# Expert dynamics on tokens sorted by their two groups of experts: two products a tile in place of four pairs and masks

## What was changed

The router becomes a routing phase. It puts each token into one of eight classes by its two experts, counts the classes, and gives every token a row in an order sorted by class, each class padded to whole tiles: 40 tiles in place of 32. In a class both slots need one 128-row group of two experts each, out of eight groups (four pairs as before, four crossed). Per token a row of 272 numbers holds the features, 12 numbers that choose the bias rows, two weights and the token's number, and the residual sum. GpSimd scatters all rows to DRAM by 32 indirect DMAs, and they are loaded back sorted, before the first step. A tile's first-layer weights come by a DMA for each tile and slot with an address from a register; second-layer weights and biases stay in SBUF and are addressed by register. The biases of the hidden layer come by a product with 12 rows, which also drives the unused half to -1e9. A step has two group products a tile and slot where it had four pairs, and no masks. There are 5 rounds, unrolled. The softplus is max(b, ln(1 + exp(min(b, 40)))). VectorE's order in a step is rewritten: on the second iteration the sums over the three sets and the velocity's term stand ahead of the wait for Ln. A finished chunk is written by four indirect DMAs. The zeros under both sorted buffers are stored in the query phase, in pieces of 512 and 544 bytes, and no longer in the load phase.

```diff
+SORTED = 40
+CROSS = (0, 1, 4, 5)
+GROUPS = ((0, 0, 0, 1, 1, 2, 4, 6), (1, 2, 3, 2, 3, 3, 5, 7))
+KINDS = 12
+META = 16
+ROW = P + META + P
+OFFSET = 2 * TOKENS
+CLAMP = 40.0
+MASKED = -1e9
...
-            for t in range(0, PADDED, R):
-                sp.dma_start(clear[t * P:(t + R) * P, :].rearrange("(p a) c -> p (a c)", p=P), blank[:, :]
-                             ).then_inc(cleared, 16)
-            sp.wait_ge(cleared, 16 * (PADDED // R))
...
+                for to in clear:
+                    n = to.shape[1] // 2 if to.shape[1] > P else P
+                    cells = to.rearrange("(p a) (b c) -> p (a b) c", p=P, c=n)
+                    sp.dma_start(cells, k.zeros[:, 0:2 * n].bitcast(FP32).unsqueeze(1).to_broadcast([P, cells.shape[1], n])
+                                 ).then_inc(cleared, 16)
+                sp.wait_ge(cleared, 16 * len(clear))
...
+                    for n, e in enumerate(CROSS):
+                        load(sp, we[:, PAIRS + n, kt, :].rearrange("p (e h) -> p e h", h=EH),
+                             d["L1_ffn_expert_w1"][e:e + 3:2, rows, :].rearrange("e p h -> p e h"))
...
+                sp.dma_start(g.w1rows, we[:, :, :, :].rearrange("p g k h -> p (g k h)")).then_inc(w1_stored, 16)
+                sp.wait_ge(w1_stored, 16)
...
+                    nc.vector.tensor_tensor(xs[:, :, P + META:ROW], tiles_of(k.x, i), xs[:, :, 0:P], ALU.add).then_inc(xr_ready, 1)
...
+                nc.vector.tensor_tensor(oh[:, :, :], over_e(cls[:, :]), rank8, ALU.is_equal).then_inc(oh_ready, 1)
...
+                c.link(nc.vector.tensor_reduce(pos[:, :], key[:, :, :], AXX, ALU.add))
+                c.link(nc.vector.tensor_copy(g.pos[:, :], pos[:, :]))
...
+    ROUNDS = SORTED // (2 * CT)
...
+                sp.wait_ge(m["scattered"], 16 * TILES)
+                for c in range(2 * ROUNDS):
+                    sp.dma_start(g.sorted[:, chunk(c), :], sorted_rows(c, slice(0, P + META))).then_inc(sorted_loaded[c], 16)
...
+                    for t in range(CT):
+                        for s in range(2):
+                            sp.dma_start(w1[c % 2][:, t, s, :], g.w1rows[:, bass.ds(group[t * 2 + s] * (2 * P), 2 * P)]
+                                         ).then_inc(w1_loaded[c % 2], 16)
...
+                    for t in range(CT):
+                        pool.indirect_dma_start(out=rows, out_offset=bass.IndirectOffsetOnAxis(
+                            ap=ids[:, c * CT + t:c * CT + t + 1], axis=0), in_=xx[u][:, t * P:(t + 1) * P], in_offset=None,
+                            bounds_check=TOKENS - 1, oob_is_err=False).then_inc(stored[u], 16)
...
+                for t in range(TILES):
+                    pool.indirect_dma_start(out=g.rows, out_offset=bass.IndirectOffsetOnAxis(ap=g.pos[:, t:t + 1], axis=0),
+                                            in_=g.stage[:, t, :], in_offset=None).then_inc(m["scattered"], 16)
...
-            def masks_of(pe, o, q, u):
-                for s in range(2):
-                    wait(pe, m["masked"], o * 8 + q * 2 + s - 1)
-                    nc.tensor.matmul(MB[s][:, :], g.sel[:, (s * PAIRS + q) * P:(s * PAIRS + q + 1) * P],
-                                     ohT[u][0:2 * E, :], start=True, stop=True).then_inc(m["mask_done"], 1)
...
+                    group = groups_of(c)
...
+                    def expert_hidden(s):
+                        h = h_use[i, n, s]
+                        hb = bank_of(h)
+                        if it == 0 and s == 0:
+                            pe.wait_ge(w1_loaded[u], 16 * 2 * CT * (i + 1))
                         wait(pe, m["hid_ready"], h - 1)
-                        for kt, x in enumerate(moving):
-                            if kt and q == 0:
-                                pe.wait_ge(m["z_read"], z + 2)
-                            last = nc.tensor.matmul(hb[:, :], weights[:, kt, :], x,
-                                                    start=kt == 0, stop=kt == len(moving) - 1)
+                        for t in range(CT):
+                            cols = slice(t * P, (t + 1) * P)
+                            nc.tensor.matmul(hb[:, cols], g.b1flat[s][:, bass.ds(group[t * 2 + s] * P, P)], kT[0:KINDS, cols],
+                                             start=True, stop=False)
+                            for kt, x in enumerate(moving):
+                                if kt and s == 0 and t == 0:
+                                    pe.wait_ge(m["z_read"], z_use["vel", i, u] + 1)
+                                last = nc.tensor.matmul(hb[:, cols], w1[u][:, t, s, kt * P:(kt + 1) * P], x[:, cols],
+                                                        start=False, stop=kt == len(moving) - 1)
                         last.then_inc(m["hid_done"], 1)
...
-                    for q in range(PAIRS):
-                        hidden(q, g.w1[:, :, q * P:(q + 1) * P])
-                        if q == 0 and after_first_hidden:
-                            after_first_hidden()
-                        if q == 1 and n == 0:
-                            pe.wait_ge(m["z_read"], z_index(i, "onehot") + 1)
-                        if q >= 1:
-                            masks_of(pe, o, q - 1, u)
-                    hidden(4, g.w1s)
-                    masks_of(pe, o, PAIRS - 1, u)
-                    pe.wait_ge(m["hid_ready"], step_hidden(i, n, STEP_H - 1)[0] + 1)
+                    expert_hidden(0)
+                    if after_first_hidden:
+                        after_first_hidden()
+                    expert_hidden(1)
+                    h = h_use[i, n, 2]
+                    wait(pe, m["hid_ready"], h - 1)
+                    for kt, x in enumerate(moving):
+                        last = nc.tensor.matmul(bank_of(h)[:, :], g.w1s[:, kt, :], x[:, :], start=kt == 0,
+                                                stop=kt == len(moving) - 1)
+                    last.then_inc(m["hid_done"], 1)
+                    if n >= 2 and i < LAST:
+                        prepare((i + 1) * 2 + u)
                     for t in range(CT):
                         cols = slice(t * P, (t + 1) * P)
                         for s in range(3):
-                            wait(pe, m["ctrl_read"], o * 12 + t * 3 + s - 2)
-                            if s == 0:
-                                last = nc.tensor.matmul(CB[s][:, c0:CTRL + 1], g.hs[u][:, cols], g.w2s[:, c0:],
-                                                        start=True, stop=True)
+                            x = t * 3 + s
+                            cb = CB[x % 4]
+                            wait(pe, m["ctrl_read"], o * SETS + x - 3)
+                            if t == 0:
+                                pe.wait_ge(m["hid_ready"], h_use[i, n, s] + 1)
+                            if s == 2:
+                                last = nc.tensor.matmul(cb[:, c0:CTRL + 1], g.hs[u][:, cols], g.w2s[:, c0:], start=True, stop=True)
                             else:
-                                nc.tensor.matmul(CB[s][:, c0:CTRL], ohT[u][:, cols], g.b2[:, s - 1, c0:],
-                                                 start=True, stop=False)
-                                if t == 0 and s == 1:
-                                    pe.wait_ge(m["masked"], o * 8 + 8)
-                                for q in range(PAIRS):
-                                    last = nc.tensor.matmul(CB[s][:, c0:CTRL], hm[u][:, s - 1, q, cols],
-                                                            g.w2[:, q, c0:], start=False, stop=q == PAIRS - 1)
+                                at = bass.ds(group[t * 2 + s] * CTRL + c0, CTRL - c0)
+                                nc.tensor.matmul(cb[:, c0:CTRL], kT[0:KINDS, cols], g.b2flat[s][:, at], start=True, stop=False)
+                                last = nc.tensor.matmul(cb[:, c0:CTRL], hp[u][:, s, cols], g.w2flat[:, at], start=False, stop=True)
                             last.then_inc(m["ctrl_done"], 1)
-                            if (t, s) == (CT - 1, 1) and not (isinstance(o, int) and o == 0):
-                                pe.wait_ge(m["state_ready"], o)
-                                transposed(ahead(i, n), state[1 - u])
+                    if o:
+                        pe.wait_ge(m["state_ready"], o)
+                        transposed(z_use[("state",) + ahead(i, n)], state[1 - u])
...
-                    nc.vector.scalar_tensor_tensor(out=L[:, :, :], in0=bb[u][:, :, :], scalar=-1.0, in1=bb[u][:, :, :],
-                                                   op0=ALU.mult, op1=ALU.min).then_inc(m["absb_ready"], 1)
-
-                def mask(o, u, hid_base):
-                    for q in range(PAIRS):
-                        for s in range(2):
-                            dve.wait_ge(m["mask_done"], o * 8 + q * 2 + s + 1)
-                            if s == 0:
-                                dve.wait_ge(m["hid_ready"], hid_base + q + 1)
```

(196 more changed lines are left out.)

472 lines of the change are left out of this document (267 added, 205 removed).

## What the kernel has to compute

```python
E, K, H, ITERS = (8, 2, 64, 2); DT = 0.1; C = 2 * D      # D = 128
logits = _gelu(xf @ router_w1 + router_b1) @ router_w2 + router_b2
topk_p, topk_i = jax.lax.top_k(softmax(logits), K)       # then normalised: flat_w, flat_idx
v, integrated = zeros_like(xf), xf
for _ in range(ITERS):
    ctx = concatenate([integrated, v], -1)
    shared_ctrl = _gelu(ctx @ shared_w1 + shared_b1) @ shared_w2 + shared_b2   # 64 hidden, 384 out
    x_sh, v_sh = _inl(shared_ctrl, integrated, v, mu)
    ctrl = the same two layers with each token's expert, for both of its experts
    x_r, v_r = _inl(ctrl, x_e, v_e, mu), weighted by flat_w and summed over the two
    x_next, v_next = sw * shared + (1 - sw) * routed
    halt = sigmoid(_gelu(integrated @ halt_w1 + halt_b1) @ halt_w2 + halt_b2)
    integrated, v = integrated + halt * (x_next - integrated), v + halt * (v_next - v)
out = xf + integration_weight * (_gelu(integrated @ refine_w1 + refine_b1) @ refine_w2 + refine_b2)

def _inl(ctrl, xs, vs, mu):
    a, b, g = split(ctrl, 3)
    v_next = sigmoid(a) * vs - softplus(b) * (xs - mu)
    return xs + DT * sigmoid(g) * v_next, v_next
```

## Where the time went without the edit

| what | value |
|---|---|
| median of 3 runs | 1702.69 us |
| profiled execution: its time, its span | 1699.44 us, 1697.7 us |
| PE busy in the span | 1355.6 us (80%) |
| DVE busy | 931.4 us (55%) |
| ACT busy | 613.3 us (36%) |
| POOL busy | 343.7 us (20%) |
| first hidden product of the dynamics on the chain | at 1061.51 us |
| refinement outputs of chunk 0, round 2 and round 3, on the chain | at 1356.22 us and at 1509.71 us |
| ACT table loads in the dynamics, one of them | 1283 ns |

### One profiled run, no edit

One profiled execution on the slowest core, in us unless ns is written; L12 is line 12 of the kernel. 1 busy time (PEld: TensorE's weight loads), 2 busy tenths in 40 slices (PEclk: granted clock), 3 DMA queues, 4 the chain that ended last, 5 costly groups with the idle time before them and its releaser, 6 DMA issues. The chain is left out here.

```text
span 1697.7 us, 20477 instructions
## 1 busy us (share of the span) xinstructions
PE 1355.6 (80%) x5884; PEld 888.0 (52%) x5885; DVE 931.4 (55%) x1782; ACT 613.3 (36%) x1272; POOL 343.7 (20%) x309
## 2 busy tenths in 40 slices
PE   2559999989999899524882327999989999999993
PEld 1437777667777678413661224544554455445442
DVE  3667888768888634225443462245544454545453
ACT  1343333323333232211330024454544454455443
POOL 1432222102222022362004544000110020011002
PEclk9779999999999989567996666999999999999997
DMA  4001111001110000062001001000000000000000
GB/s 148 0 8 31 32 32 32 16 21 33 33 36 30 1 4 0 1 205 66 20 20 49 22 6 44 1 1 1 7 7 1 1 12 0 0 6 6 0 0 12
DMA packets 55264, 40.13 MB, mean 24 GB/s; under 512 B 8979, under 2 KB 51364, under 8 KB 55220
## 3 DMA queue, kind: packets, MB, share of 16 engines
q1 hardware_dynamic: 53172, 35.40, 6.9%
q0 software_dynamic: 2048, 4.20, 0.8%
HBM read 17.39 MB, written 9.31 MB: 16 GB/s over the span
## 5 line engine op out<-in xcount | busy, mean ns | idle before, releaser
L2065 PE MATMUL bank<-dyn_w,masked_hidden 128*128 128x384 f32 (+1 forms) x1024 | 314.4, 451 | 0.2
L2065 PEld LDWEIGHTS bank<-dyn_w,masked_hidden 128*128 128x128 f32 x1024 | 186.6, 192 | 81.6 <-issue 10.1
L688 POOL TENSOR_TENSOR grad_h_hl<-grad_h,grad_h_hl 128x512 fp32r<-128x512 f32 x64 | 83.0, 1297 | 346.6 <-ACT grad_h_hl L667 346.6
L140 DVE TENSOR_TENSOR masked_hidden<-pair_hidden,bank 128x512 f32<-128x512 f32 x128 | 82.2, 684 | 92.1 <-PE bank L1998 86.4
L675 ACT CAST grad_r_hl<-bank 128x128 fp32r<-128x128 f32 x64 | 17.0, 266 | 220.7 <-PE bank L638 220.7
L2214 DVE SCALAR_TENSOR_TENSOR softplus<-ctrl_b,softplus 128x1536 f32<-128x1536 f32 x16 | 28.1, 1758 | 109.6 <-ACT softplus L2108 109.6
L2185 DVE SCALAR_TENSOR_TENSOR softplus<-ctrl_b 128x1536 f32<-128x1536 f32 x16 | 28.1, 1758 | 101.2 <-ACT ctrl_b L2147 101.2
L2145 ACT ACTIVATE tanh_a_g<-bank 128x256 f32<-128x256 f32 x96 | 36.9, 385 | 113.7 <-PE bank L2065 113.7
L630 PEld LDWEIGHTS bank<-grad_hT,theta_proj 128*128 128x128 f32 x512 | 68.8, 196 | 6.5 <-ACT grad_hT L670 1.0
L630 PE MATMUL bank<-grad_hT,theta_proj 128*128 128x128 f32 x512 | 69.5, 280 | 0.0
L1988 POOL TENSOR_TENSOR x_minus_mu<-state,mu 128x512 f32<-128x512 f32 x8 | 10.1, 1266 | 274.8 <-DVE state L2243 274.8
(11 more groups left out here) (421 smaller groups left out, 3153.7 us busy)
## 6 DMA issues: line engine op xcount, KB each, us to landing
grad_kT<-kT SPq DMA_DIRECT2D x66, 128.0 KB, 2.0
grad_k<-ktok SPq DMA_DIRECT2D x64, 64.0 KB, 1.8
w_natural<-L_ffn_w SPq DMA_DIRECT2D x16, 256.0 KB, 6.7
sorted_in<-blank SPq DMA_DIRECT2D x3, 832.0 KB, 8.2
sorted_tokens<-sorted_in SPq DMA_DIRECT2D x3, 832.0 KB, 7.6
sorted_out<-expert_outputs SPq DMA_DIRECT2D x3, 832.0 KB, 4.3
x_res<-L_attn_x SPq DMA_DIRECT2D x8, 256.0 KB, 4.9
b_spread<-L_ffn_b SPq DMA_DIRECT2D x8, 256.0 KB, 6.6
```

Of the source, the lines that this page charges most:

```text
L140: return nc.vector.tensor_tensor(out, a, b, ALU.mult)
L688: nc.gpsimd.tensor_tensor(hp[a][:, 1, :], h[a][:, :], hp[a][:, 0, :], ALU.subtract).then_inc(m["h_low"], 1)
L2065: last = nc.tensor.matmul(CB[s][:, c0:CTRL], hm[u][:, s - 1, q, cols], g.w2[:, q, c0:], start=False, stop=q == PAIRS - 1)
```

## A guess before measuring

From 1061 us on, TensorE was taken to bound the kernel. Savings of 50 us in the rounds against bare additions summed to -6 us; 15 us for the clock gave a forecast of 1708 us, range 1640 to 1785.

## Timing with the edit

Change in run time: +7.1%.

The kernel takes 1825.72 us, the median of 4 runs (1814.35 to 1829.69), against 1704.09 us before; the ratio is 1.0706, with a 95% interval of 1.0645 to 1.0766. The profiled execution's span went from 1697.7 to 1824.2 us, 126.5 us longer.

A forecast was written before the change was run, and what follows sets the result against it.

The forecast's parts named there:

- balance of large terms: Whole kernel: added and saved terms sum to near zero, -6 us before the clock's 15; faster 0.42, same 0.12, slower 0.46.
- 44 us ahead of the first step: Ahead of the first step: scatter, landing, reload and first transposes about 46 us, routing about 8, 10 given back without zeros.
- 50 us off the rounds: In the rounds: twenty steps of 28 us take 565 us against 614 for sixteen before, so 50 us less.
- 15 to the clock: In the new rounds: TensorE busy about two thirds, so its clock drops somewhat from 0.98; 15 us added.
- strongest way to the other side: In the rounds: clock falls to half, each step grows by some 5 us, kernel 1790 us; slower in all had 0.46.
- The step of 28 us: Each new step, with refinements: hidden products, GELU, Exp, Ln, table loads, VectorE's passes and transposes end it; estimated 28 us.
- the forecast's quarter: Second layer: a quarter of the pair products kept per tile, over 40 tiles for 32, about 98 us of 314.

## Review

### Why the prediction was wrong

The forecast was 1708 us (1640 to 1785), no change as a balance of large terms; the kernel took 1825.72, 7.1% more than before. The terms were named rightly, and their sum failed at one of them above all: the clock.

The prediction added 44 us ahead of the first step, took 50 us off the rounds and gave 15 to the clock (9 us more in all, which is 1712 and not the 1708 it wrote). The profiled spans put the 126.5 us thus: 70 us more ahead of the first product, 28 us less in the rounds and 6 more in the tail at the clock that extra products on zeros hold up, and 78 us for the lower clock.

- **The main cause: TensorE's clock was at half for much of the new rounds.** The step that failed is the 15 us for it, out of a guess between a clock of 0.58 and one of 0.98. It was worth some 77 us: with products of zeros ahead of the waits, and nothing else changed, the clock of the third and fourth round went from 0.68 and 0.71 to 0.99 and 0.97, these rounds from 133 to 116 and 115 us, and the kernel from 1825.72 to 1749.16 us. All four executions of either kernel agree (a clock of 0.78 to 0.79 over the whole span, and of 0.87). Before the change TensorE was busy for 144 of 153 us in a round. The change took its work away, and waits of 2.7 to 3.1 us for ScalarE came in; after such a wait the two records of a group product took 1.65 us where they had taken 0.91, and most of the second iteration's hidden layer ran at 0.50. At the low clock TensorE was still busy for 115 of 133 us, so it looked like the bound engine. The Trainium skill, "TensorE: Matmul & The Clock Gate", section "HAM oscillation — how this bites in real kernels", tells of a kernel that falls to the low clock at every one of its waits, because the work between two waits is shorter than the wait. This trace agrees in part: the clock fell behind waits here too (2.67 us of wait, 0.50 some 2 us later), but the work between them was far longer than the wait, and once it fell behind 5.7 us of work without a gap.

  Why the clock stayed low is open. Waits alone are not it: a round of before had one of 3.05 us too, the clock went to 0.50 for some 7 us and came back. In the changed kernel's third round the low stretches lasted from 10 to 27 us, with TensorE busy for most of each. The zeros filled the waits and also changed what TensorE does; no run parts the two.

  The prediction's strongest way to the other side, 1790 us with 5 us a step from a half clock, named the mechanism and was the better forecast; the clock cost 3.8 us a step (649.5 us for the five rounds, 574.0 with the zeros, over twenty steps).

- **The step of 28 us came near at the higher clock, the saving did not.** Reckoned from Exp, Ln, table loads and VectorE's passes, twenty steps were to take 565 us. With the waits filled the five rounds took 574 us (1705.6 less 1131.6); as changed they took 649.5. Part of that agreement is luck, since the zeros themselves stood on the chain of waits for 6.3% of a stretch of 115 us in the third round, by estimate 7 us a round. The mistake was to take the chain through ScalarE and VectorE as what would set the time: with Ln and its two table loads left out the kernel gained only 19.7 us, and the middle rounds 3.5 each, since TensorE at the low clock still filled them. And the saving of 50 us was against 614 us for four rounds of before, each counted as the 153.5 of the third; they took 601.8 (the first took 142.4), so even at 574 us the rounds save 28.

- **The sort was named as bare, but sized too small.** The prediction had 44 us more ahead of the first step (46 for scatter, landing, reload and first transposes, 8 for the routing, 10 back for the zeros that are no longer stored in the load phase). The first product came 70.3 us later: 57.3 from the first scatter on, since ten loads are issued on one queue ahead of the first weights, 14.7 for the longer routing, and 1.7 back (GpSimd's first pass over the input came 5.2 us earlier, at 22.4 us for 27.6; where the rest of that went no run shows). That the scatter is bare is shown: with 4 of 32 scatters the kernel came down by 35.3 us, the 35 that 28 of them take in the trace.

- **The padding was counted, and costs a whole round.** 40 tiles for 32 make five rounds in place of four; the fifth left out took 138.6 us off, to 1687.17 us, 1% under the time before. In the forecast the fifth round was to cost 113.

So the gain on TensorE did exist: the pair products fell from 314 us to 170, and to 133 with the zeros, at a clock of 0.89 to 0.99. The 98 of the forecast's quarter weren't reached even then: a record holds TensorE for 0.42 us (133 us over 320), where it held it for 0.31 (314 over 1024). The gain went into a fifth round, into 70 us of sorting that nothing covers, and above all into a clock that the fuller kernel had held. What the changed kernel would take at the full clock without the extra products isn't measured; with them it stays 2.85% over the kernel before, so it isn't shown that the clock alone makes the whole loss.

### What to carry to other kernels

Where a change takes work from an engine that is bound and always busy, reckon the rest of its work at both clocks: look for the waits of a few microseconds that the change will open in each step, and where they come in every step price the slow case in full (here the rounds ran at 0.66 to 0.75). Products of zeros ahead of the waits are a test of it. Fixed work that becomes a stage of its own (a scatter, a reload, a queue that issues loads in order) is added in full, with the issue time of everything that stands ahead of the first use. Padding to whole tiles is paid in whole rounds of the loop.

### What was not expected of the hardware

A busy TensorE did not bring its clock back at a time that could be foretold from these traces. In the first step, after 57 us with little work on TensorE (4.3 us busy), the same products ran up to 1143 us in the changed kernel and in the one with zeros ahead of its waits (whose first extra products start at 1143.11 us). In slices of 3 us (length, busy of PE, PEld, DVE, ACT and POOL, granted clock, DMA), first the changed kernel, where the clock stayed at 0.50 until about 1166 us with TensorE busy all the time, then the one with zeros, where it rose at about 1142 us:

```profile
1140.00:1143.00 3.00, 3.00 (x7) 1.06 (x6) 0.00 (x0) 1.12 (x3) 0.00 (x0) 0.50 0.00 0
...
1164.00:1167.00 3.00, 3.00 (x7) 0.78 (x5) 0.00 (x0) 1.87 (x3) 0.00 (x0) 0.57 0.00 0
```

```profile
1140.00:1143.00 3.00, 3.00 (x9) 1.46 (x9) 0.00 (x0) 1.24 (x4) 0.00 (x0) 0.71 0.00 0
1143.00:1146.00 3.00, 3.00 (x14) 1.54 (x12) 0.00 (x0) 1.38 (x8) 0.00 (x0) 1.00 0.00 0
```

So part of the 16.5 us by which the first round differs (123.8 and 107.3) is not owed to the zeros, though still to the clock; the rounds behind it carry the reading.

The kernel before had such a fall too, but a short one. TensorE waited 3.05 us for the new state, up to 1421.18 us, and the clock was back before 1428 us:

```profile
1419.00:1422.00 3.00, 0.82 (x4) 0.72 (x4) 1.90 (x3) 0.00 (x0) 0.87 (x1) 0.79 0.00 0
1422.00:1425.00 3.00, 3.00 (x9) 2.11 (x8) 0.00 (x0) 0.59 (x1) 0.40 (x1) 0.50 0.00 0
1425.00:1428.00 3.00, 3.00 (x10) 2.08 (x9) 1.17 (x1) 1.20 (x4) 0.00 (x0) 0.57 0.00 0
```

With the zeros in place the third round's longest wait for the state, 3.38 us up to 1414.72 us, cost only some 3 us at 0.50. So a wait of 3 us goes before a short fall in two of the three kernels and before long ones in the changed kernel, and what TensorE does behind the wait is the untested rival to the wait itself.
